# Gated graph layer: two additions leave GpSimd, the last scaling goes to ScalarE, and ScalarE's step gets another order

## Chip, core and metric

One Trainium2 chip, one of its cores. The metric is the device time of one execution in microseconds (us). Before the change the median of three runs is 4122.1 us (4112.38 to 4126.75).

## What is computed

Four graph layers on 50,000 nodes of 128 features, each as `x = layernorm(x + layer(x))`, over 62,500 edges (12,500 random ones, and one from each node to itself). The second layer, L1, is the gated one that the change touches:

```python
msg_e = nodes[edge_src] @ W_msg.T + b_msg
messages = segment_sum(msg_e, edge_dst)
msg = messages + mean(nodes, axis=0)
gi = msg @ w_ih.T + b_ih
gh = nodes @ w_hh.T + b_hh
r = sigmoid(i_r + h_r); z = sigmoid(i_z + h_z)
n = tanh(i_n + r * h_n)
h_next = (1 - z) * n + z * nodes
out = layer_norm(h_next, gamma, beta) + messages     # and outside: layernorm(nodes + out)
```

The first layer is a SAGE convolution with relu, the third one without, and the fourth three graph convolutions with gelu between them.

## The kernel before

The nodes are cut into 98 blocks of 512 (128 partitions x 4 rows x 128 features, one `[128, 512]` tile in f32). The program runs six phases one after the other: L0, L1, L2 and the three convolutions CV1, CV2, CV3. Before them come a preparation, in which VectorE, TensorE and ScalarE sort the edges into lists of rows to gather, and in each phase a short `spill` for the edges that don't fit. Each engine has its own program, written out by hand; `steps` (L432) runs a step function for each block number k, with the first and last steps unrolled and the middle as a loop over eight slots. In a step an engine works on several blocks at once, each at another point of its way: `j = k.back(n)` is the block n behind. `after(engine, stage, phase, block)` is a wait on that stage's semaphore; `.then_inc(stage[...])` says that it is done. So the order of the work on an engine is the order of the lines in its step function, and nothing else sets it.

The way of a block through L1, with the stage names: SyncE loads its own rows (`own`) and the spilled sums (`vt`); GpSimd gathers neighbour rows (L665). ScalarE scales the own rows (`scale_own`, L1148, into `so`). TensorE transposes `own` (L919), transposes and sums `so`, `vt` and the gathered rows (L921 to L929), and ScalarE evicts both banks (L1156 to `own_T`, L1158 to `gT`, stage `turned_out`). TensorE multiplies by `W_msg` (L947, stage `product`). VectorE adds the degree times `b_msg` (L1747, into `scaled`, stage `message`). TensorE turns the message (L971), ScalarE evicts it (L1197, to `u`). TensorE computes the gates (L955 to L964); ScalarE takes two sigmoids (L1187, L1191) and the tanh (L1168), VectorE the products between them (L1725, L1733), GpSimd `(old - new) * update` (L725, L728), VectorE adds the new state (L1768). TensorE turns it back (L940), ScalarE evicts it (L1164, to `state`). VectorE takes its statistics (L1530, L1537, L1546), GpSimd the power -0.5 (L686), VectorE the bias `nb` (L1551), ScalarE normalises (L1178). VectorE multiplies by gamma (L1739).

To that the residual is added. GpSimd has made it: own rows plus message (L715, stage `own_message`), and beta over that (L718, stage `own_ready`), both into `extra`. VectorE adds it (L1754, stage `residual`), takes statistics again, and after the second half of the same power operation it scales the block with four instructions (L1632 in `finish`, stage `result`); SyncE stores it.

The lags in L1: gates at k-3, tanh and its products at k-4, state at k-5, eviction of the state at k-6, first normalisation at k-7, residual at k-8, final scaling at k-9. The power of a step serves blocks k-7 and k-9 at once. Blocks own eight slots (R) for `own`, `own_T`, `extra`, and four (S) for the other tiles. `bank[0]` to `bank[3]` are each one PSUM bank used in turn by own rows, sums, product, and the turned message and state.

Of the kernel before, what the change touches and what calls it, by code (L numbers as in the profile page):

```python
# [5 lines left out]
ALU = mybir.AluOpType  # L6
# [61 lines left out]
    "own_ready": (L1, CV1),  # L68
# [55 lines left out]
def build(nc, x, src, dst, Wl, bl, Wr, br, W_msg, b_msg, w_ih, w_hh, b_ih, b_hh, gamma, beta,  # L124
          w_self, b_self, w_neigh, b_neigh, W1, b1, W2, b2, W3, b3, out):
    with ExitStack() as ctx:
# [36 lines left out]
        bias_parts = sb("bias_parts", [P, 5, A, D], BF16)  # L163
# [3 lines left out]
        BIAS = {L0: (0, bl_), L2: (1, bself_), CV1: (2, bc1_), CV2: (3, bc2_), CV3: (4, bc3_)}  # L167
# [88 lines left out]
        junk = sb("junk", [P, 2, HALF], BF16)  # L256
# [33 lines left out]
        junk_sq = sb("junk_sq", [P, 2, A, D], BF16)  # L290

# [162 lines left out]
        def _(sp):  # L454
# [11 lines left out]
            with nc.allow_non_contiguous_dma(reason="three numbers a partition, once"):  # L466
                sp.dma_start(gate_b[:, 0, :], b_ih.rearrange("(g p) -> p g", p=P)).then_inc(s_weights, 16)
                sp.dma_start(gate_b[:, 1, :], b_hh.rearrange("(g p) -> p g", p=P)).then_inc(s_weights, 16)

# [75 lines left out]
        def _(pool):  # L545
# [48 lines left out]
            pool.wait_ge(s_weights, 16 * 22)  # L594
# [110 lines left out]
            def dense_gru(n):  # L705
# [40 lines left out]
        def _(pe):  # L746
# [4 lines left out]
            pe.wait_ge(s_weights, 16 * 22)  # L751
# [161 lines left out]
            def dense_gru(k):  # L913
# [76 lines left out]
        def _(act):  # L990
# [161 lines left out]
            def dense_gru(k):  # L1152
                if k.exists():
# [4 lines left out]
                    nc.scalar.copy(gT[:, k.s3, :], bank[1][:, :]).then_inc(stage["turned_out"], 1)  # L1158
                j = k.back(6)
# [10 lines left out]
                j = k.back(7)  # L1170
                if j.exists():

                    after(act, "shifted1", L1, j)
                    after(act, "state_out", L1, j)
                    after(act, "result", L1, j.back(S))
# [647 lines left out]
```

## Time and profile before

| | |
|---|---|
| median of the runs | 4122.1 us |
| the profiled execution, its span | 4119.9 us, 4118.2 us |
| VectorE (DVE) busy | 3610.1 us, 88% |
| TensorE (PE) busy | 3247.2 us, 79% |
| ScalarE (ACT) busy | 2852.6 us, 69% |
| GpSimd (POOL) busy | 2418.2 us, 59% |
| mean granted TensorE clock | 0.936 of full |
| L1, start of the first own transpose (L919) to start of the last final scaling (L1632) | 1124.3 to 2278.0 us |

The profile is of one execution. Its shares are means over six phases and the preparation, so an engine at 88% may be full in one phase and half idle in another; stretches inside a phase tell more. The busy time of an instruction runs from its start to its end, so it holds the time in which it stands in the queue's front and is held back by another engine. Instructions of one engine overlap by some tens of nanoseconds, which is why the time from start to start is used for what one costs its engine.

### The profile page before, as it was taken

To read this page: it belongs to the slowest core of one execution; us is meant where nothing else is said; L and a number is where in the kernel's file an instruction comes from. 1 tells how busy PE (TensorE), PEld (TensorE's weight loads), DVE (VectorE), ACT (ScalarE), POOL (GpSimd) and SP (SyncE) were. 2 spreads that over 40 slices of the span, in tenths; PEclk is the share of its full clock that TensorE was granted. 3 is DMA by queue.
4 is the path that set the end of the run, shared out by engine and by line. 5 is a ranking of instruction groups with operands and counts; after the bars stand their busy time and mean duration, and the time that the engine had idled before them with its cause. 6 is when DMAs were issued, how large, how long until landed. Compare 5 with 4: busy or idle time off the path is not lost.

```text
span 4118.2 us, 102803 instructions
## 1 busy us (share of the span) xinstructions
PE 3247.2 (79%) x21790; PEld 2583.2 (63%) x21790; DVE 3610.1 (88%) x14851; ACT 2852.6 (69%) x9197; POOL 2418.2 (59%) x2623
## 2 busy tenths in 40 slices
PE   7659669999798888888886699977776578867776
PEld 2224359999665555555553588876666567756665
DVE  8988868888669999999999588878888789979998
ACT  8669759999655555555554477766666577757777
POOL 5000043444178888888886544428888688865552
PEclk9879879999899999999998899999999899989999
DMA  9400145555322222222220466647777689978886
GB/s 361 164 1 0 10 122 167 166 168 167 116 75 82 84 83 81 81 81 81 81 81 33 151 198 197 196 150 243 250 252 255 221 278 295 295 230 284 275 276 218
DMA packets 369034, 673.98 MB, mean 164 GB/s; under 512 B 66028, under 2 KB 70118, under 8 KB 368754
## 3 DMA queue, kind: packets, MB, share of 16 engines
q1 hardware_dynamic: 329746, 593.07, 43.2%
q0 software_dynamic: 39008, 78.21, 7.7%
q14 instruction: 229, 1.88, 0.1%
q8 instruction: 51, 0.84, 0.1%
HBM read 438.49 MB, written 232.57 MB: 163 GB/s over the span
## 4 chain that ended last, share of the span: by engine, by line
DVE 35%; PE 29%; issue 18%; POOL 8%; ACT 5%; DMA 3%; DVEq 2%; ACTq 0%; POOLq 0%; SPq 0%
DVE bn L1530 5%; PE bank L886 5%; POOL rows_in L665 5%; DVE arena L1632 5%; PE bank L884 4%; DVE arena L1522 3%; ACT arena L1072 3%; PE bank L764 3%; POOL pow_out L686 3%; DVE arena L1512 3%; PE bank L863 2%; PE bank L866 2%; DVE arena L1747 2%; PE bank L858 2%; DVE arena L1611 2%
## 5 line engine op out<-in xcount | busy, mean ns | idle before, releaser
L665 POOL DMA_INDIRECT rows_in<-y,idx_now x588 | 636.1, 1082 | 181.5 <-issue 95.8
L1063 ACT ACTIVATE arena<-bank,scale_all 128x128 f32<-128x128 f32 x1960 | 556.0, 370 | 200.4 <-PE bank L847 194.9
L847 PE MATMUL bank<-rows_in,arena 128*128 128x128 f32 x3920 | 546.6, 284 | 132.1 <-DMA rows_in<-y,idx_now 99.3
L847 PEld LDWEIGHTS bank<-rows_in,arena 128*128 128x128 f32 x3920 | 495.2, 198 | 152.9 <-issue 151.5
L686 POOL TENSOR_TENSOR pow_out<-pow_in,powers 128x4 f32<-128x4 f32 (+1 forms) x296 | 431.8, 1459 | 158.6 <-DVE pow_in L1546 118.6
L886 PE MATMUL bank<-straight,arena 128*128 128x128 f32 x3136 | 469.8, 278 | 0.0
L665 POOL DMA_INDIRECT rows_in<-x,idx_now x392 | 395.3, 1008 | 124.7 <-issue 80.7
L886 PEld LDWEIGHTS bank<-straight,arena 128*128 128x128 f32 x3136 | 438.3, 196 | 9.9
L1530 DVE BATCH_NORM_STATS2 bn<-arena 128x6 f32<-128x128 f32 x1960 | 424.1, 277 | 22.1 <-ACT arena L1114 11.5
L1512 DVE TENSOR_SCALAR arena<-iota_f,key_f 128x256 f32<-128x256 f16 x1176 | 367.1, 354 | 64.6 <-DMA spill_even<-over_sum,over_to 32.7
L863 PE MATMUL bank<-ident,arena 128*128 128x128 f32 x1960 | 306.6, 280 | 146.2 <-DVE arena L1522 146.2
L1072 ACT COPY arena<-bank 128x512 f32<-128x512 f32 x490 | 294.2, 600 | 175.0 <-PE bank L866 173.8
L1522 DVE SCALAR_TENSOR_TENSOR arena<-arena,own_g 128x128 f32<-128x128 f32 x1176 | 332.5, 343 | 80.0 <-issue 40.0
L658 POOL COPY idx_now<-gidx 128x2 int32 (+1 forms) x588 | 149.9, 255 | 413.3 <-PE bank L847 412.9
L1178 ACT ACTIVATE arena<-arena,nb,pow_out 128x128 f32<-128x128 f32 x392 | 161.5, 482 | 274.5 <-DVE nb L1551 274.5
L863 PEld LDWEIGHTS bank<-ident,arena 128*128 128x128 f32 x1960 | 229.3, 144 | 166.5 <-issue 83.5
L880 PE MATMUL bank<-bias_parts,ones_b 128*128 128x512 bf16 x490 | 191.8, 391 | 151.9 <-DVE arena L1600 80.4
L866 PE MATMUL bank<-ident,arena 128*128 128x128 f32 x1960 | 300.1, 277 | 0.0
L627 POOL DMA_INDIRECT over_rows<-in_x_dram,over_idx_now x1 | 1.2, 1200 | 458.9 <-DVE over_idx_now L1489 458.9
L1632 DVE TENSOR_SCALAR arena<-arena,pow_out,nb 128x128 f32<-128x128 f32 x392 | 268.9, 745 | 0.0
L1107 ACT ACTIVATE arena<-arena,nb,rs 128x128 f32<-128x128 f32 x588 | 248.0, 488 | 8.9 <-DVE nb L1551 8.9
L665 POOL DMA_INDIRECT rows_in<-in_x_dram,idx_now x196 | 197.2, 1006 | 79.1 <-POOL idx_now L658 39.8
(316 smaller groups left out, 9398.1 us busy)
## 6 DMA issues: line engine op xcount, KB each, us to landing
arena<-y SPq DMA_DIRECT2D x388, 256.0 KB
arena<-spill_even SPq DMA_DIRECT2D x294, 256.0 KB
arena<-spill_odd SPq DMA_DIRECT2D x294, 256.0 KB
y<-arena SPq DMA_DIRECT2D x291, 256.0 KB
x<-arena SPq DMA_DIRECT2D x194, 256.0 KB
arena<-x SPq DMA_DIRECT2D x194, 256.0 KB
spill_even<-arena SPq DMA_DIRECT2D x1, 25344.0 KB, 71.6
spill_odd<-arena SPq DMA_DIRECT2D x1, 25344.0 KB, 138.1
```

The costliest lines, as they stand in the source:

```text
L665: pool.indirect_dma_start(rows_in[:, k.slot, t, :], None, SOURCE[ph], bass.IndirectOffsetOnAxis(ap=idx_now[:, k.slot, t:t + 1], axis=0)).t ...
L686: pool.tensor_tensor(pow_out[:, j.slot, lo:hi], pow_in[:, j.slot, lo:hi], exponents[:, lo:hi], ALU.pow).then_inc(stage["powered"], 1)
L847: last = nc.tensor.matmul(sub(sum_bank(ph, k), a), hot_of(k, a // 2)[:, a % 2 * P:(a % 2 + 1) * P], rows_in[:, k.slot, a // 2, :], start=T ...
L863: nc.tensor.matmul(sub(into, a), sub(so[:, k.s3, :], a), ident[:, :], start=a == 0, stop=False, is_transpose=True, skip_group_check=True)
L866: last = nc.tensor.matmul(sub(into, a), sub(vt[:, k.s3, :], a), ident[:, :], start=False, stop=a == A - 1, is_transpose=True, skip_group_c ...
L886: last = nc.tensor.matmul(sub(into, a), sub(gT[:, k.s3, :], a), w_sum, start=False, stop=True, skip_group_check=True)
L1063: last = nc.scalar.activation(sub(u[:, k.s3, :], a), sub(sum_bank(ph, k), a), ACT.Copy, scale=scale_col(SCALE[ph][0], k, a))
L1072: nc.scalar.copy(gT[:, k.s3, :], turn_bank(ph, k)[:, :]).then_inc(stage["turned_out"], 1)
L1512: last = V.tensor_scalar(hot_of(k, t), iota_f[:, :], key_f[:, LIST[ph], bass.ds(k.b * 2 + t, 1)], None, ALU.is_equal)
L1522: last = V.scalar_tensor_tensor(out=sub(so[:, k.s3, :], a), in0=sub(own[:, k.slot, :], a), scalar=col(SCALE[ph][1], k, a), in1=sub(u[:, k. ...
L1530: last = V.bn_stats(bn6[:, k.slot, a, :], sub(rows, a))
L1632: last = V.tensor_scalar(sub(result_of(ph, k), a), sub(res_of(ph, k), a), rs_, nb[:, k.slot, a:a + 1], ALU.mult, ALU.add)
```

## The change

- The final scaling of a block in L1 (four instructions, stage `result`) is no longer on VectorE, but on ScalarE, at the end of its step.
- Own rows plus message (stage `own_message`) is made on VectorE, at block k-2, where GpSimd made it at k-3. VectorE's last addition waits for `own_message`.
- Beta is no longer added to `extra`. It is laid into the product's bank by a bf16 matmul of ones against a split beta (three bf16 parts), so it is in `message`. As the gates must not see it, beta is taken off the mean of the nodes, which enters their constants.
- ScalarE's step in L1 has a new order: the evictions, then `scale_own` of the next block, then the rest, and the first normalisation (block k-7) and the new scaling (block k-9) last.
- One DMA and one row of the bias split more in the preparation. `junk` becomes a view of `junk_sq`.

```diff
-    "own_ready": (L1, CV1),
+    "own_ready": (CV1,),
...
-        BIAS = {L0: (0, bl_), L2: (1, bself_), CV1: (2, bc1_), CV2: (3, bc2_), CV3: (4, bc3_)}
+        beta_col = sb("beta_col", [P, 1])
+        BIAS = {L0: (0, bl_), L2: (1, bself_), CV1: (2, bc1_), CV2: (3, bc2_), CV3: (4, bc3_), L1: (5, beta_)}
...
@@ GpSimd, dense_gru
-                j = k.back(3)
-                if j.exists():
-
-                    after(pool, "message", L1, j)
-                    after(pool, "residual", L1, j.back(R))
-                    pool.tensor_tensor(extra[:, j.slot, :], own[:, j.slot, :], scaled[:, j.s3, :],
-                                       ALU.add).then_inc(stage["own_message"], 1)
-                    after(pool, "own_message", L1, j)
-                    pool.tensor_tensor(v3(extra[:, j.slot, :]), v3(extra[:, j.slot, :]), each(beta_),
-                                       ALU.add).then_inc(stage["own_ready"], 1)
@@ TensorE, dense_gru
                     after(pe, "message", L1, j.back(1))
+                    nc.tensor.matmul(bank[2][:, :], ones_b[:, :], bias_parts[:, BIAS[L1][0], :, :].rearrange("p a d -> p (a d)"),
+                                     start=True, stop=False, skip_group_check=True)
                     for a in range(A):
                         last = nc.tensor.matmul(sub(bank[2], a), sub(gT[:, j.s3, :], a), weights_T[:, 0, :],
-                                                start=True, stop=True)
+                                                start=False, stop=True, skip_group_check=True)
@@ ScalarE, dense_gru
                     nc.scalar.copy(gT[:, k.s3, :], bank[1][:, :]).then_inc(stage["turned_out"], 1)
+                if k.back(-1).exists():
+                    scale_own(k.back(-1))
                 j = k.back(6)
...
-                j = k.back(7)
...
-                    last.then_inc(stage["normed1"], 1)
-                if k.back(-1).exists():
-                    scale_own(k.back(-1))
                 j = k.back(3)
...
                     nc.scalar.copy(u[:, j.s3, :], bank[3][:, :]).then_inc(stage["msg_out"], 1)
+                j = k.back(7)
...
+                    last.then_inc(stage["normed1"], 1)
+                j = k.back(9)
+                if j.exists():
+
+                    after(act, "shifted", L1, j)
+                    after_stores(act, L1, j.back(S))
+                    room = j.back(-PAIR[L1][1]).slot
+                    for a in range(A):
+                        last = nc.scalar.activation(sub(result_of(L1, j), a), sub(res[:, j.s3, :], a), ACT.Identity,
+                                                    bias=nb[:, j.slot, a:a + 1], scale=pow_out[:, room, A + a:A + a + 1])
+                    last.then_inc(stage["result"], 1)
@@ VectorE, dense_gru
                     variance_eps(L1, inner, mv_1, 0, "1")
+                j = k.back(2)
+                if j.exists():
+
+                    after(dve, "message", L1, j)
+                    after_loads(dve, L1, j)
+                    after(dve, "residual", L1, j.back(R))
+                    V.tensor_tensor(extra[:, j.slot, :], own[:, j.slot, :], scaled[:, j.s3, :],
+                                    ALU.add).then_inc(stage["own_message"], 1)
                 if outer.exists():
...
-                    after(dve, "own_ready", L1, j)
+                    after(dve, "own_message", L1, j)
                     V.tensor_tensor(res[:, j.s3, :], res[:, j.s3, :], extra[:, j.slot, :], ALU.add).then_inc(stage["residual"], 1)
...
-                if end.exists():
-                    finish(L1, end)
...
-                    V.tensor_copy(mean_col[:, :], bank[1][:, 0:1]).then_inc(s_mean, 1)
+                    V.tensor_tensor(mean_col[:, :], bank[1][:, 0:1], beta_col[:, :], ALU.subtract).then_inc(s_mean, 1)
```

The order on ScalarE, one step of L1, before. `bank` is what it evicts, `own_n` belongs to `scale_own`, `gate_c` to the sigmoids and the tanh, `nb,pow_out` to the normalisation:

```order
L1156 COPY arena<-bank 128x512 [waits old_less_new,turned]
L1158 COPY arena<-bank 128x512 [waits product]
L1164 COPY arena<-bank 128x512 [waits normed1,stats1,state_turned]
L1168 ACTIVATE arena<-arena,gate_c 128x512 [waits candidate_in]
L1178 ACTIVATE arena<-arena,nb,pow_out 128x128 [waits result,state_out,shifted1]
L1178 ACTIVATE arena<-arena,nb,pow_out 128x128 x3
L1148 ACTIVATE arena<-arena,own_n 128x128 [waits turned,loaded2]
L1148 ACTIVATE arena<-arena,own_n 128x128 x3
L1187 ACTIVATE arena<-bank,gate_c 128x512 [waits state,gates_rh]
L1191 ACTIVATE arena<-bank,gate_c 128x512 [waits kept,gates_zn]
L1197 COPY arena<-bank 128x512 [waits gates_zn,msg_turned]
```

and with the change (the lines have new numbers; L1142 is `scale_own`, L1189 the normalisation, L1199 the new scaling):

```order
L1150 COPY arena<-bank 128x512 [waits old_less_new,turned]
L1152 COPY arena<-bank 128x512 [waits product]
L1142 ACTIVATE arena<-arena,own_n 128x128 [waits turned,loaded3]
L1142 ACTIVATE arena<-arena,own_n 128x128 x3
L1160 COPY arena<-bank 128x512 [waits normed1,stats1,state_turned]
L1164 ACTIVATE arena<-arena,gate_c 128x512 [waits candidate_in]
L1170 ACTIVATE arena<-bank,gate_c 128x512 [waits state,gates_rh]
L1174 ACTIVATE arena<-bank,gate_c 128x512 [waits kept,gates_zn]
L1180 COPY arena<-bank 128x512 [waits gates_zn,msg_turned]
L1189 ACTIVATE arena<-arena,nb,pow_out 128x128 [waits result,state_out,shifted1]
L1189 ACTIVATE arena<-arena,nb,pow_out 128x128 x3
L1199 ACTIVATE arena<-arena,nb,pow_out 128x128 [waits stored5,shifted]
```

The scaling of the own rows has moved ahead of four other operations, and the normalisation, with its wait for `shifted1`, behind three.

The order on VectorE in L1, before, from the last addition of a step (L1754) to the variance of its second statistics (L1546):

```order
L1754 TENSOR_TENSOR arena<-arena 128x512 [waits own_ready,scaled1]
L1551 SCALAR_TENSOR_TENSOR nb<-mv,pow_out 128x4 [waits powered] x2
L1530 BN_STATS bn<-arena 128x6 [waits residual]
L1530 BN_STATS bn<-arena 128x6 x3
L1768 TENSOR_TENSOR arena<-arena 128x512 [waits kept]
L1537 BN_AGGR mv<-bn 128x2 [waits stats]
L1537 BN_AGGR mv<-bn 128x2 x3
L1632 TENSOR_SCALAR arena<-arena,pow_out,nb 128x128 [waits stored0,shifted]
L1632 TENSOR_SCALAR arena<-arena,pow_out,nb 128x128 x3
L1546 TENSOR_SCALAR pow_in<-mv 128x4 [waits aggr]
```

and with the change, from the new addition (L1746) on (L1751 is the product with gamma, L1759 the message, L1766 the last addition, L1555 `nb`, L1780 the state):

```order
L1746 TENSOR_TENSOR arena<-arena 128x512 [waits residual,loaded6,message]
L1751 TENSOR_TENSOR arena<-arena,rows_bc 128x512 [waits normed1]
L1759 SCALAR_TENSOR_TENSOR arena<-rows_bc,deg_d,bank 128x128 [waits msg_turned,own_message,product]
L1759 SCALAR_TENSOR_TENSOR arena<-rows_bc,deg_d,bank 128x128 x3
L1766 TENSOR_TENSOR arena<-arena 128x512 [waits own_message,scaled1]
L1555 SCALAR_TENSOR_TENSOR nb<-mv,pow_out 128x4 [waits powered] x2
L1534 BN_STATS bn<-arena 128x6 [waits residual]
L1534 BN_STATS bn<-arena 128x6 x3
L1780 TENSOR_TENSOR arena<-arena 128x512 [waits kept]
L1541 BN_AGGR mv<-bn 128x2 [waits stats]
L1541 BN_AGGR mv<-bn 128x2 x3
L1550 TENSOR_SCALAR pow_in<-mv 128x4 [waits aggr]
```

The four scalings between `BN_AGGR` and the variance are gone, and one addition of two tiles stands ahead of the product with gamma.

## Rows read from the trace of the kernel before

**Rows 1.** Busy time of each engine in three stretches of L1, columns in its first line.

```profile
core 0: us, PE busy (x) PEld busy (x) DVE busy (x) ACT busy (x) POOL busy (x), PEclk, DMA share, GB/s
1160.00:1200.00 40.00, 39.43 (x185) 25.23 (x183) 27.21 (x71) 23.55 (x52) 35.45 (x34) 1.00 0.22 60
1300.00:2000.00 700.00, 603.85 (x2717) 395.15 (x2716) 697.22 (x2156) 411.27 (x922) 601.79 (x493) 0.96 0.26 82
1709.20:1718.00 8.80, 8.79 (x37) 6.40 (x38) 8.69 (x28) 3.93 (x8) 6.78 (x7) 0.81 0.34 105
```

**Rows 2.** Waits, 1300 to 2000 us: waiter, releaser, us in total, times, longest.

```profile
ACT arena L1178 <- DVE nb L1551: 172.4, 61, 2.9
PE bank L919 <- ACT arena L1148: 96.1, 61, 2.2
```

**Rows 3.** Timeline of one step: start us, us, engine, line, operation, [idle before, releaser].

```profile
1696.91 2.87 DVE L1632 TENSOR_SCALAR arena<-arena,pow_out,nb 128x128 f32<-128x128 f32 x4
...
1697.89 0.66 PE L919 MATMUL bank<-ident,arena 128*128 128x128 f32 x4 [2.02 <-ACT arena L1148]
...
1699.25 1.03 PE L929 MATMUL bank<-arena,rows_in 128*128 128x256 f32 x4
...
1699.70 0.16 DVE L1546 TENSOR_SCALAR pow_in<-mv 128x4 f32<-128x4 f32 x1
...
1702.71 0.72 ACT L1168 ACTIVATE arena<-arena,gate_c 128x512 f32<-128x512 f32 x1 [0.82 <-DVE arena L1733]
...
1702.84 2.05 POOL L686 TENSOR_TENSOR pow_out<-pow_in,powers 128x8 f32<-128x8 f32 x1 [1.04 <-DVE pow_in L1546]
...
1704.30 0.68 DVE L1754 TENSOR_TENSOR arena<-arena 128x512 f32<-128x512 f32 x1
...
1704.87 1.25 POOL L715 TENSOR_TENSOR arena<-arena 128x512 f32<-128x512 f32 x1
...
1704.92 1.30 DVE L1551 SCALAR_TENSOR_TENSOR nb<-mv,pow_out 128x4 f32<-128x4 f32 x2
...
1706.20 1.27 POOL L718 TENSOR_TENSOR arena<-arena,rows_bc 128x512 f32<-128x512 f32 x1
1706.34 1.65 ACT L1178 ACTIVATE arena<-arena,nb,pow_out 128x128 f32<-128x128 f32 x4 [2.91 <-DVE nb L1551]
...
1706.93 1.09 DVE L1768 TENSOR_TENSOR arena<-arena 128x512 f32<-128x512 f32 x1
...
1708.23 2.86 DVE L1632 TENSOR_SCALAR arena<-arena,pow_out,nb 128x128 f32<-128x128 f32 x4
```

**Rows 4.** Line L971, 1225 to 2200 us: count, ns min/median/max, first and last start.

```profile
L971 PE MATMUL bank<-ident,arena x344: 272/273/273, 1229.2 to 2197.9; 128*128 128x128 f32 x172
```

**Rows 5.** Timeline of VectorE in the drain of L1.

```profile
2240.52 2.85 DVE L1632 TENSOR_SCALAR arena<-arena,pow_out,nb 128x128 f32<-128x128 f32 x4
...
2251.25 1.08 DVE L1632 TENSOR_SCALAR arena<-arena,pow_out,nb 128x128 f32<-128x128 f32 x4
...
2256.03 0.23 DVE L1551 SCALAR_TENSOR_TENSOR nb<-mv,pow_out 128x4 f32<-128x4 f32 x2 [0.80 <-POOL pow_out L686]
...
2256.96 0.67 DVE L1768 TENSOR_TENSOR arena<-arena 128x512 f32<-128x512 f32 x1
```

**Rows 6.** Line L1512 on VectorE in L1, min/median/max ns.

```profile
L1512 DVE TENSOR_SCALAR arena<-iota_f,key_f x196: 324/340/1427, 1121.5 to 2190.1; 128x256 f32<-128x256 f16 x196
```

**Rows 7.** Timeline of TensorE around a bias matmul of a convolution.

```profile
3304.01 0.38 PE L880 MATMUL bank<-bias_parts,ones_b 128*128 128x512 bf16 x1 [1.05 <-DVE arena L1600]
3304.22 1.05 PE L886 MATMUL bank<-straight,arena 128*128 128x128 f32 x8
```

**Rows 8.** Timeline of TensorE in the ramp, its last transposes of two steps.

```profile
1180.60 0.60 PE L971 MATMUL bank<-ident,arena 128*128 128x128 f32 x4
...
1189.70 0.60 PE L971 MATMUL bank<-ident,arena 128*128 128x128 f32 x4
```

**Rows 9.** The page's group of GpSimd's first gather, idle time before it last.

```profile
L627 POOL DMA_INDIRECT over_rows<-in_x_dram,over_idx_now x1 | 1.2, 1200 | 458.9 <-DVE over_idx_now L1489 458.9
```

More of the change, by code:

```diff
@@ L162, in build @@
         bl_, br_, bmsg_, gamma_, beta_, bself_, bneigh_, bc1_, bc2_, bc3_ = range(10)
-        bias_parts = sb("bias_parts", [P, 5, A, D], BF16)
+        bias_parts = sb("bias_parts", [P, 6, A, D], BF16)
         gate_b = sb("gate_b", [P, 2, 3])
@@ L255, in build @@
         row_n = sb("row_n", [P, 3])
-        junk = sb("junk", [P, 2, HALF], BF16)
         over_key_f = sb("over_key_f", [P, 1])
@@ L290, in build @@
         junk_sq = sb("junk_sq", [P, 2, A, D], BF16)
+        junk = junk_sq.rearrange("p t a d -> p t (a d)")
         bank = [ctx.enter_context(nc.psum_tensor(f"bank{i}", [P, BLK], F32)) for i in range(8)]
@@ L468, in _ @@
                 sp.dma_start(gate_b[:, 1, :], b_hh.rearrange("(g p) -> p g", p=P)).then_inc(s_weights, 16)
+                sp.dma_start(beta_col[:, :], beta.rearrange("(g p) -> p g", p=P)).then_inc(s_weights, 16)
             sp.wait_ge(s_zero_tile, 1)
@@ L593, in _ @@
             pool.wait_ge(s_const, 1)
-            pool.wait_ge(s_weights, 16 * 22)
+            pool.wait_ge(s_weights, 16 * 23)
             pool.wait_ge(s_weights_out, 1)
@@ L750, in _ @@
             nc.tensor.transpose(bank[7][0:1, 0:P], row_n[:, 0:1], ident[:, :]).then_inc(s_row_turned, 1)
-            pe.wait_ge(s_weights, 16 * 22)
+            pe.wait_ge(s_weights, 16 * 23)
             for i in range(9):
@@ L1169, in dense_gru @@
                                          ).then_inc(stage["candidate"], 1)
-                j = k.back(7)
[L1171 to L1175, printed above, removed]
-                    room = j.back(-PAIR[L1][0]).slot
-                    for a in range(A):
-                        last = nc.scalar.activation(sub(res[:, j.s3, :], a), sub(state[:, j.s3, :], a), ACT.Identity,
-                                                    bias=nb_1[:, j.slot, a:a + 1], scale=pow_out[:, room, a:a + 1])
-                    last.then_inc(stage["normed1"], 1)
-                if k.back(-1).exists():
-                    scale_own(k.back(-1))
                 j = k.back(3)
@@ L1197, in dense_gru @@
                     nc.scalar.copy(u[:, j.s3, :], bank[3][:, :]).then_inc(stage["msg_out"], 1)
+                j = k.back(7)
+                if j.exists():
+                    after(act, "shifted1", L1, j)
+                    after(act, "state_out", L1, j)
+                    after(act, "result", L1, j.back(S))
+                    room = j.back(-PAIR[L1][0]).slot
+                    for a in range(A):
+                        last = nc.scalar.activation(sub(res[:, j.s3, :], a), sub(state[:, j.s3, :], a), ACT.Identity,
+                                                    bias=nb_1[:, j.slot, a:a + 1], scale=pow_out[:, room, a:a + 1])
+                    last.then_inc(stage["normed1"], 1)
[4 more added lines that the diff above has]
+                    room = j.back(-PAIR[L1][1]).slot
+                    for a in range(A):
+                        last = nc.scalar.activation(sub(result_of(L1, j), a), sub(res[:, j.s3, :], a), ACT.Identity,
+                                                    bias=nb[:, j.slot, a:a + 1], scale=pow_out[:, room, A + a:A + a + 1])
+                    last.then_inc(stage["result"], 1)
             act.wait_ge(s_roots, 1)
@@ L1735, in dense_gru @@
                     variance_eps(L1, inner, mv_1, 0, "1")
+                j = k.back(2)
+                if j.exists():
+                    after(dve, "message", L1, j)
[3 more added lines that the diff above has]
+                                    ALU.add).then_inc(stage["own_message"], 1)
                 if outer.exists():
```

## The prediction

> **What bounds the kernel now.** I read the page first for the shares, then the stretches by engine, then the waits, the timeline of one step, and last single lines. All that the change touches runs in the gated layer; its steady part fills the window from 1300 to 2000 us. There VectorE is busy 697.2 of 700 us, ScalarE 411.3, GpSimd 601.8, TensorE 603.9 at a granted clock of 0.96 [rows 1]. VectorE never pauses, so the layer is bound by its queue. The two longest waits belong to others: ScalarE stands 172.4 us for the bias `nb` of its normalisation, and TensorE 96.1 us for ScalarE to scale the next block's own rows [rows 2].
>
> One step is read from where a line starts again: the final scaling L1632 begins at 1696.91 and at 1708.23 us [rows 3], 11.3 us apart. Over the stage, TensorE's last transposes of a step, L971, begin at 1229.2 us for the first and 2197.9 us for the last of 344/4 = 86 groups [rows 4]: 968.7/85 = **11.40 us a step**, the number that the change has to lower.
>
> The 11.3 us of VectorE are not all work. The pair of small operations L1551 takes 1.30 us while GpSimd's L715 runs beside it, and 0.23 us in the drain without it; the addition L1768 takes 1.09 against 0.67; the four scalings L1632 take 2.87 against 1.08 [rows 3, 5]. That is 1.07 + 0.42 + 1.79 = 3.3 us a step in which VectorE stands behind a 128x512 addition, subtraction or multiplication of GpSimd. Of those GpSimd has four a step, and two of them go.
>
> **VectorE after the change.** It loses L1632: from its start to the next line's start is 1699.70 - 1696.91 = 2.79 us [rows 3]. It gains one 128x512 addition of two SBUF tiles, own rows plus message; the like addition L1754 holds it from 1704.30 to 1704.92, 0.62 us [rows 3]. The last addition reads its operand one semaphore earlier, at no cost. 11.32 - 2.79 + 0.62 = 9.15 us. This keeps the stalls of L1551 and L1768: their blockers L715 and L718 are gone, but GpSimd's next operations, L725 and L728, need only the tanh, which begins at 1702.71 and takes 0.72 us, before the power L686 ends at 1704.89 [rows 3]. So they move up into the freed places. Bounds: with no stall 9.15 - 1.07 - 0.42 = 7.66. With both GpSimd operations each stopping VectorE as long as it was ever seen, 1.09 us (L1512, 1427 against a median of 340 ns [rows 6]), 7.66 + 2.18 = 9.84. I take 9.15, by the rows nearest to it.
>
> **TensorE after the change.** It gains one bf16 matmul 128x512 that lays beta under the message product. In another layer the same form starts at 3304.01, the next matmul at 3304.22 [rows 7]: 0.21 us a step. What TensorE needs without waiting shows in the ramp, before VectorE is loaded: L971 starts at 1180.60 and again at 1189.70 [rows 8], 9.10 us with the clock at 1.00 [rows 1]. 9.10 + 0.21 = 9.31 us. The wait of 2.02 us before L919 for the own rows' scaling [rows 3] should go: ScalarE now scales right behind its evictions, not behind the normalisation that waits for `nb`. Next it could be late for the eviction of `state`, which shares a bank with the turned message of L971, and for `message` from VectorE. L971 stands at the end of TensorE's step, while ScalarE evicts `state` right behind the scaling of the own rows, and VectorE starts on `message` as soon as its product is there, so both have most of a step and I cost them at nothing. If that cover goes, each late microsecond is one of the step.
>
> **ScalarE after the change.** It gains four scalings 128x128; the same form as L1178 takes 1.65 us for four [rows 3]. Its step is 411.3/700 x 11.4 = 6.7 us busy, so 8.3 after. The normalisation, moved last, issues the same four instructions; queued behind it now are the new scaling and then the next step's evictions. Between the end of the message copy and the next `own_T` copy stand 2 x 1.6 = 3.2 us, while TensorE takes 2.4 us for the transposes and sums that those copies wait for (from L919 at 1697.89 to the end of L929 at 1700.28 [rows 3]). The copies start a microsecond late, but TensorE reads `gT` and overwrites the banks only a step later. Cost nothing. For stores, the result leaves in the same step as before.
>
> **GpSimd after the change.** It loses 1.25 + 1.27 us (L715, L718) [rows 3] of 601.8/700 x 11.4 = 9.8: 7.3 us. The new addition on VectorE can hold back the power operation by its own 0.6 us. VectorE has its addition, L1739, the four of L1747 and L1754 to do before it needs the powers, about 2.9 us, and the power takes 2.05. I cost it at nothing; its worst is some 0.2 us a step on an engine with as much to spare. The gathers move past nothing.
>
> **Once only.** One row more of bias is split on GpSimd, which then idles 458.9 us before its first gather [rows 9]: hidden. One small DMA more on SyncE's queue before the weights are complete: bounds 0 and 2 us, I take 1. `mean` minus beta replaces a copy: nothing.
>
> **The sum.** The three engines need 9.31 (TensorE), 9.15 (VectorE), 8.3 (ScalarE). The largest decides; since the first two lie so close and each waits for the other somewhere, I add 0.14 us and take 9.45 us a step. 85 x (11.40 - 9.45) = 166 us. The ramp gains what its last three steps were over 9.45 and loses 0.2 in the others: nothing. In the drain five steps of 2251.25 - 2240.52 = 10.73 us [rows 5] are VectorE's and lose 2.17 each: 11 us. Less 1 for the DMA: 176. The profiled execution took 4119.9 us, so 3944; the median of the runs shown, 4122.1, lies 2 above, so **3946 us**. A measurement of this kernel tells about 0.3%, 12 us, from no change.
>
> **Rivals.**
> *VectorE stays the bound.* L725 and L728 stop it for the full 2.18 us: 9.84 a step, 85 x 1.56 = 133, and 4 in the drain: 3986 us. For it: an f16 comparison, L1512, was stopped too [rows 6], so there are more places to be caught. Against: TensorE would then pause, which shifts the places and gives VectorE slack. Chance 0.16.
>
> *The power holds VectorE.* The power operation can now slip in between the new addition and L1739. If it stopped VectorE as the large ones do, up to 2.05 us, and I take 1.6 since part of its row is time in which it waits itself, that would come on top of 9.15: 10.75 us, 85 x 0.65 = 55, so 4067. Against it stands L1754, which begins at 1704.30 inside the power (1702.84 to 1704.89) and takes an undisturbed 0.68 us [rows 3]. Chance 0.04. This is what the Trainium skill, page "SBUF — State Buffer", section "SBUF: two separate sides", would give: a VectorE operation with two SBUF inputs and a GpSimd operation that reads SBUF exclude one another, and the first keeps the shared port pair for its whole instruction. By that rule the new VectorE addition is of the kind that contends. The trace agrees for L715 and L718, and not for the power.
>
> *ScalarE keeps its wait.* It idles 172.4/61 = 2.8 us a step for `nb` [rows 2]. If it waits so at the end of its step too, it needs 8.3 + 2.8 = 11.1 us: 85 x 0.3 + 2, so about 4095, still just faster. Against: `nb` is written 1.5 us behind L1747, and the normalisation now comes after both sigmoids and the message copy. Chance 0.05.
>
> *The clock drops in every step: slower.* TensorE's clock falls now and then behind its pause; such a stretch shows 0.81 over 8.8 us [rows 1], which costs 0.19 x 8.8 = 1.7 us, though over 700 us it is 0.96, a drop in about every fourth step. If the new order makes TensorE wait once a step on ScalarE, whose evictions now come behind two normalisations, and each wait is followed by a drop, a step is 9.31 + 1.7 + the wait. It is slower from a wait of 0.4 us; at today's 2.0 it is 13.0, +1.6 x 85 = +137, 4259 us. Against: waits of 2 us are there today with few drops. Chance 0.03.
>
> *It does nothing.* The three engines gain room but some chain across steps holds 11.4 us: 4122. Nothing in the rows shows such a chain, VectorE never waits. Chance 0.02.
>
> **The numbers.** The forecast, steps of 9.31 to 9.6 us, has 0.70 and alone spans 3934 to 3960. To hold 8 in 10 the range takes in VectorE as the bound and its sum's errors upward, and a ramp and drain somewhat shorter than I count: 3925 to 3995. Faster: 0.70 + 0.16 + 0.04 + 0.05 = 0.95; within 0.3%: 0.02; slower: 0.03.
>
> **What would show it.** L971 groups 9.3 to 9.6 us apart; TensorE without a wait before L919 and at a clock near 1.00 in 1300 to 2000 us; VectorE waiting for the product before its four message operations; L1551 and L1768 still stretched, now beside L725 and L728; ScalarE about 88% busy. Wrong if VectorE is still at 99%, if TensorE waits for ScalarE, or if the time between L971 groups is over 9.9 us.

## The result, and the profile after

The changed kernel takes **4003.1 us** (median of 4 runs, 4001.2 to 4008.2) against 4123.9 for the kernel before beside it: ratio 0.9714, interval [0.9701, 0.9726]. That is 120.8 us faster, where 176 were forecast; the range ended 8 us lower, at 3995. The profiled run took 4004.4 us, its span is 4002.5; the kernel before was profiled in a run 4 us below its median, so the two spans shown next differ by 115.7.

Cut at the starts of GpSimd's overflow gathers, one ahead of each layer, the two spans come apart like this (columns as in [rows 1]). The kernel before:

```profile
533.50:1112.00 578.50, 522.41 (x4413) 500.23 (x4413) 469.00 (x2369) 495.59 (x1864) 224.62 (x299) 0.96 0.51 157
1112.00:2283.40 1171.40, 966.57 (x4321) 631.15 (x4321) 1106.34 (x3441) 657.88 (x1472) 962.84 (x792) 0.93 0.24 77
2283.40:2772.90 489.50, 432.08 (x3629) 410.17 (x3629) 379.69 (x1871) 348.66 (x982) 225.72 (x300) 0.97 0.61 184
2772.90:3247.90 475.00, 327.39 (x2453) 304.91 (x2453) 410.96 (x1675) 319.56 (x1374) 383.85 (x399) 0.90 0.74 245
3247.90:3671.80 423.90, 318.24 (x2453) 288.91 (x2453) 373.50 (x1577) 311.91 (x1374) 350.64 (x399) 0.95 0.85 272
3671.80:4118.20 446.40, 307.81 (x2452) 284.84 (x2452) 400.88 (x1960) 329.28 (x982) 217.90 (x298) 0.96 0.80 258
```

The changed kernel, with the steady stretch of L1 as a last line:

```profile
534.50:1111.20 576.70, 508.83 (x4364) 497.54 (x4413) 467.77 (x2363) 495.46 (x1864) 226.49 (x298) 0.97 0.51 157
1111.20:2109.30 998.10, 927.33 (x4370) 610.88 (x4419) 915.20 (x3154) 794.47 (x1864) 724.63 (x596) 0.97 0.29 91
2109.30:2601.40 492.10, 423.27 (x3580) 412.31 (x3629) 380.24 (x1871) 348.78 (x982) 222.89 (x301) 0.96 0.61 183
2601.40:3095.90 494.50, 315.68 (x2404) 302.31 (x2453) 411.37 (x1675) 319.99 (x1374) 394.76 (x399) 0.89 0.71 236
3095.90:3519.20 423.30, 315.59 (x2405) 293.90 (x2453) 372.33 (x1577) 312.44 (x1374) 349.70 (x399) 0.94 0.86 273
3519.20:4002.50 483.30, 321.58 (x2403) 303.41 (x2452) 401.67 (x1960) 328.90 (x982) 216.80 (x298) 0.91 0.73 239
1300.00:2000.00 700.00, 684.56 (x3256) 450.29 (x3291) 678.83 (x2327) 589.32 (x1389) 546.44 (x439) 1.00 0.31 97
```

From top to bottom: L0, L1, L2, CV1, CV2, CV3. **L1 gave 173.3 us, near the 176 of the forecast. CV1, whose code the change does not touch, lost 19.5, and CV3 36.9**; the preparation, L0, L2 and CV2 moved by 1.2 together. In CV3 VectorE has the same 1960 instructions and the same 401 us of work in both; what grew is its idle time.

L1 first. The line numbers have moved: L965 is the old L971, L1555 the old L1551, L1780 the old L1768, L717 and L720 the old L725 and L728. The groups of L965 in the steady part, the longest waits from 1300 to 2000 us, and parts of one step, in this order:

```profile
L965 PE MATMUL bank<-ident,arena x356: 272/273/273, 1227.0 to 2063.8; 128*128 128x128 f32 x178
```

```profile
ACT arena L1174 <- PE bank L958: 98.9, 74, 1.7
POOL pow_out L688 <- DVE pow_in L1550: 79.6, 61, 3.4
```

```profile
1707.86 1.30 DVE L1555 SCALAR_TENSOR_TENSOR nb<-mv,pow_out 128x4 f32<-128x4 f32 x2
...
1709.15 0.60 PE L911 MATMUL bank<-ident,arena 128*128 128x128 f32 x4
...
1709.87 1.10 DVE L1780 TENSOR_TENSOR arena<-arena 128x512 f32<-128x512 f32 x1
...
1718.45 0.60 PE L911 MATMUL bank<-ident,arena 128*128 128x128 f32 x4
```

356/4 = 89 groups, (2063.8 - 1227.0)/88 = 9.51 us a step ([rows 4]: 11.40). Most steps are 9.30 us (L911 to L911 above): TensorE is busy 98% at full clock, and of the waits of [rows 2] the second is gone and the first is down to 6.1 us. ScalarE now waits for TensorE instead.

Now CV3. VectorE's waits there, the kernel before (3710 to 4095 us) and then the changed one (3550 to 3980): waiter, releaser, us in total, times, longest.

```profile
DVE arena L1611 <- issue: 3.2, 20, 0.2
```

```profile
DVE arena L1526 <- issue: 34.1, 9, 4.0
DVE arena L1615 <- issue: 2.8, 18, 0.2
```

Nine times VectorE stands still for 3.8 us with no releaser, once in each turn of the loop of eight steps, ahead of the first L1526 of the turn, where the loop begins. One such place in the timeline, a normal step ahead of it and one behind:

```profile
3624.82 1.12 DVE L1526 SCALAR_TENSOR_TENSOR arena<-arena,own_g 128x128 f32<-128x128 f32 x4
...
3629.07 1.12 DVE L1526 SCALAR_TENSOR_TENSOR arena<-arena,own_g 128x128 f32<-128x128 f32 x4
...
3637.33 1.14 DVE L1526 SCALAR_TENSOR_TENSOR arena<-arena,own_g 128x128 f32<-128x128 f32 x4 [3.72 <-issue]
...
3641.65 1.12 DVE L1526 SCALAR_TENSOR_TENSOR arena<-arena,own_g 128x128 f32<-128x128 f32 x4
```

What the DMA queues did in the two windows (queue, kind, packets, MB, share), the kernel before and then the changed one:

```profile
q14 instruction: 7, 0.06, 0.0%
```

```profile
q14 instruction: 54, 0.44, 0.3%
```

Queue 14 carries code: 0.44 MB / 54 = 8 KB a packet. I take a packet for a block of 128 instructions of VectorE; that is an assumption, which the counts below bear out. Some five packets a turn arrive in the changed kernel, hardly any in the kernel before. The stalls have counterparts in the kernel before: in CV1, nine of 4.25 us at L1522, 38.2 us in all. The page of the kernel before already hinted at it, in the group of L1522: of 80.0 us idle 40.0 were put down to "issue".

CV1 of the changed kernel stalls twice a turn. One turn:

```profile
2800.12 0.89 DVE L1526 SCALAR_TENSOR_TENSOR arena<-arena,own_g 128x128 f32<-128x128 f32 x3 [3.05 <-issue]
...
2803.22 0.35 DVE L1526 SCALAR_TENSOR_TENSOR arena<-arena,own_g 128x128 f32<-128x128 f32 x1 [2.21 <-issue]
```

**Theory A**: at the end of a turn VectorE branches back to the loop's start (the back edge), and the fetch of the instructions there costs time or not by where in VectorE's stream the loop begins. The change made VectorE's stream 94 instructions shorter up to the end of L1 (the last scaling of each step that is written out and what it issues, less the addition), so every later loop moved. **Theory B**: the moved tiles in memory, or what L1 hands over, slow CV1 and CV3.

### The profile page after: what moved, and what is told of

The parts are those of the page before. It is cut to its first block, busy times and chain, and to the rows that moved or that the text cites. A ratio compares the mean times of both kernels' runs of the same rounds, so it can differ in the third digit from the quotient of the medians.

```text
span 4002.5 us, 102665 instructions
## 1 busy us (share of the span) xinstructions
PE 3184.9 (80%) x21595; PEld 2583.7 (65%) x21888; DVE 3418.8 (85%) x14557; ACT 2990.3 (75%) x9589; POOL 2197.1 (55%) x2448
## 4 chain that ended last, share of the span: by engine, by line
PE 31%; DVE 31%; issue 19%; POOL 9%; ACT 4%; DMA 3%; DVEq 3%; ACTq 0%; SPq 0%; POOLq 0%
POOL rows_in L667 5%; DVE bn L1534 4%; PE bank L876 4%; PE bank L878 4%; DVE arena L1526 4%; ACT arena L1066 3%; POOL pow_out L688 3%; DVE arena L1516 3%; PE bank L756 3%; PE bank L855 2%; PE bank L858 2%; DVE arena L1615 2%; PE bank L850 2%; DVE junk_sq L1340 2%; DVE mv L1541 2%
## 5 line engine op out<-in xcount | busy, mean ns | idle before, releaser
L688 POOL TENSOR_TENSOR pow_out<-pow_in,powers 128x4 f32<-128x4 f32 (+1 forms) x296 | 470.4, 1589 | 170.8 <-DVE pow_in L1550 121.2
L1066 ACT COPY arena<-bank 128x512 f32<-128x512 f32 x490 | 293.9, 600 | 232.7 <-PE bank L858 230.8
L855 PE MATMUL bank<-ident,arena 128*128 128x128 f32 x1960 | 311.8, 283 | 176.7 <-DVE arena L1526 176.5
L1526 DVE SCALAR_TENSOR_TENSOR arena<-arena,own_g 128x128 f32<-128x128 f32 x1176 | 332.4, 342 | 124.3 <-issue 84.6
L660 POOL COPY idx_now<-gidx 128x2 int32 (+1 forms) x588 | 174.8, 298 | 453.6 <-PE bank L839 452.9
L855 PEld LDWEIGHTS bank<-ident,arena 128*128 128x128 f32 x1960 | 234.1, 146 | 195.0 <-issue 119.6
L858 PE MATMUL bank<-ident,arena 128*128 128x128 f32 x1960 | 305.4, 280 | 0.0
L858 PEld LDWEIGHTS bank<-ident,arena 128*128 128x128 f32 x1960 | 240.2, 146 | 0.0
L1065 ACT COPY arena<-bank 128x512 f32<-128x512 f32 x196 | 114.7, 585 | 163.8 <-PE bank L858 163.8
L1604 DVE SCALAR_TENSOR_TENSOR arena<-bank,nrm_inv,arena 128x128 f32<-128x128 f32 x784 | 218.5, 338 | 0.1
```

The source lines that it names most:

```text
L688: pool.tensor_tensor(pow_out[:, j.slot, lo:hi], pow_in[:, j.slot, lo:hi], exponents[:, lo:hi], ALU.pow).then_inc(stage["powered"], 1)
L855: nc.tensor.matmul(sub(into, a), sub(so[:, k.s3, :], a), ident[:, :], start=a == 0, stop=False, is_transpose=True, skip_group_check=True)
L858: last = nc.tensor.matmul(sub(into, a), sub(vt[:, k.s3, :], a), ident[:, :], start=False, stop=a == A - 1, is_transpose=True, skip_group_c ...
L1066: nc.scalar.copy(gT[:, k.s3, :], turn_bank(ph, k)[:, :]).then_inc(stage["turned_out"], 1)
L1526: last = V.scalar_tensor_tensor(out=sub(so[:, k.s3, :], a), in0=sub(own[:, k.slot, :], a), scalar=col(SCALE[ph][1], k, a), in1=sub(u[:, k. ...
```

## The experiments

### Moving loops without changing work

The tool is a number of waits on a semaphore that was raised long ago, in VectorE's code for the overflow ahead of a layer, where VectorE idles. Two waits make one instruction of about 0.1 us (94 of them took 9.5 us). For 94 ahead of L2, in the changed kernel:

```diff
                     V.tensor_copy(over_to[:, :], over_pick[:, 2:3]).then_inc(over_matched, 1)
+                    for _ in range(2 * {2: 94}.get(ph, 0)):
+                        dve.wait_ge(s_lists, 1)
                     dve.wait_ge(over_added, c * 16 + 16)
```

The same with `{2: 34}` in the kernel before, and with `{0: 89}` and `{0: 89, 2: 5}` in the changed one.

**after_pad94_L2**, the later loops of the changed kernel back in their old places:

> The changed kernel with 94 more instructions in VectorE's stream (waits on a semaphore that has long been raised), in the spill ahead of L2, where VectorE idles: the stalled loops of CV1 and CV3 lie again where they lay in the kernel before; nothing that computes differs, and no tile moves. Theory A (VectorE's instruction fetch behind the back edge of a loop, decided by where in the stream the loop begins): CV3 back from 483.3 to about 446 us, CV1 from 494.5 to about 475, the whole at 4003 - 56 = 3947 us, and instruction fetches on queue 14 back from 275 to about 230. Theory B (the changed tiles in memory, or what L1 hands over, slow CV1 and CV3): 4003 us, CV3 at 483 and CV1 at 494.

3940.7 us, ratio to before 0.9567 [0.9553, 0.9580]. CV1 476.3, CV3 447.1. Its CV3, first line, and its code packets there:

```profile
3498.00:3944.00 446.00, 305.26 (x2403) 285.37 (x2452) 400.20 (x1960) 329.29 (x982) 217.93 (x298) 0.96 0.80 259
```

```profile
q14 instruction: 13, 0.11, 0.1%
```

**before_pad34_L2**, the kernel before with those two loops in the changed kernel's places:

> The kernel before with 34 more instructions in VectorE's stream at the same place: its loops of CV1 and CV3 begin at the places, counted in blocks of 128 instructions, that they have in the changed kernel. Theory A: CV3 from 446.4 to about 483 us, CV1 from 475.0 to about 494, the whole 4122 + 56 = about 4178 us. Theory B: 4122 us, within 0.3%.

4176.3 us, 1.0141 [1.0121, 1.0162]. CV1 495.5, CV3 486.5:

```profile
3689.00:4175.00 486.00, 320.94 (x2403) 302.86 (x2452) 401.55 (x1960) 329.49 (x982) 217.03 (x298) 0.90 0.73 238
```

```profile
q14 instruction: 56, 0.46, 0.3%
```

**before_layout**, the changed kernel's tiles in the kernel before:

```diff
+        beta_col = sb("beta_col", [P, 1])
-        bias_parts = sb("bias_parts", [P, 5, A, D], BF16)
+        bias_parts = sb("bias_parts", [P, 6, A, D], BF16)
-        junk = sb("junk", [P, 2, HALF], BF16)
+        junk = junk_sq.rearrange("p t a d -> p t (a d)")
```

> The kernel before with the changed kernel's tiles in memory alone (one more column, six pieces of bias for five, the junk tile laid into another), no instruction stream longer than by the one or two that fill them. Theory A: 4122 us within 0.3%, CV1 475 and CV3 446. Theory B, in its form that the tiles' places slow the transfers: CV1 and CV3 up by 20 and 37 us, about 4178 us.

4117.9 us, 1.0000 [0.9985, 1.0014], CV1 475.7, CV3 445.3. So the tiles' places do not slow them. Nor does what L1 hands over: after_pad94_L2 hands over the same and is fast. Theory B is out. Instructions that compute nothing give the changed kernel 62 us back (56 had been lost), and cost the kernel before 56. With the loops behind L1 at the same places the change is worth 4120.6 - 3940.7 = **180 us**.

**after_pad89_L0**, every loop behind the first shifted:

> The changed kernel with 89 such waits in the spill ahead of L0, so that every later loop of VectorE begins 89 instructions further: by theory A, with loops kept while they touch at most three blocks of 128, the stalls go in L0 (about 35 us), in L1 (about 17), in CV1 (49, those that the kernel before had too included) and in CV3 (34): 4003 - 135 = about 3868 us, between 3855 and 3900, and fetches on queue 14 fall from 275 to under 100. If the place matters but not by this count of blocks: anywhere between 3940 and 4010. Theory B: 4003 us.

3956.9 us, 0.9607 [0.9594, 0.9621], where about 3868 were expected: the fetches went where they should, the time only in part. The loops, by length, by the instruction within a block of 128 at which each begins, and by the blocks it touches when counted from the start of the stream as built:

```
loop, length      before        changed       + 89 ahead of L0
L0,  297          113, 4 blocks 113, 4        74, 3
L1,  400/380      68, 4         41, 4         2, 3
L2,  261          80, 3         114, 3        75, 3
CV1, 301          84, 4         118, 4        79, 3
CV2, 271          114, 4        20, 3         109, 3
CV3, 303          60, 3         94, 4         55, 3
code packets, L0 to CV3
                  60 64 11 59 13 12   60 63 13 59 12 57   16 23 13 14 11 13
```

A loop in three blocks gets 11 to 23 packets in its layer, one in four 56 to 64, but for CV2 of the kernel before, whose fourth block is entered by a single instruction, its branch; CV1 there enters its fourth by one too, and fetches. So the edge is known to within some five instructions and no better. Counted in all fourteen kernels, six loops each, this holds without another exception: 11 to 23 packets with three blocks, 56 to 64 with four, and 72 in the one loop that touches five. In the CV1 turn shown above, the second stall stands ahead of instruction 10 of the loop, by this count the first of the next block (118 + 10 = 128).

Packets alone are no stall. L1 of the kernel before gets 64 of them, and VectorE has no idle time put down to issue there (busy 697.22 of 700 us); why they cost nothing there is open. In the changed kernel the same layer has 16.6 us of it, 8 times. What the fetches cost differs:

- L0 kept its 577 us, though some 34 us of VectorE's stalls went. TensorE is its busiest engine (277.6 of 300 us from 700 to 1000, at full clock; VectorE 258.8), so VectorE had the room.
- L1 went from 998.1 to 974.4: without fetches every step is 9.30 to 9.31 us.
- CV3 went to 446.8.
- **CV1 went up, from 494.5 to 508.6, without a single stall.**

### Why CV1 without stalls is slower

One step of CV1 in after_pad89_L0, and the start of the next L1571; GpSimd's power and the VectorE lines around it:

```profile
2637.20 1.13 DVE L1528 SCALAR_TENSOR_TENSOR arena<-arena,own_g 128x128 f32<-128x128 f32 x4
...
2637.59 2.16 POOL L688 TENSOR_TENSOR pow_out<-pow_in,powers 128x4 f32<-128x4 f32 x1
...
2638.25 0.61 DVE L1518 TENSOR_SCALAR arena<-iota_f,key_f 128x256 f32<-128x256 f16 x2
...
2639.78 0.17 DVE L1571 TENSOR_SCALAR nrm_e<-pow_out 128x4 f32<-128x4 f32 x1 [0.93 <-POOL pow_out L688]
...
2644.96 0.17 DVE L1571 TENSOR_SCALAR nrm_e<-pow_out 128x4 f32<-128x4 f32 x1 [0.94 <-POOL pow_out L688]
```

The same lines in the kernel before:

```profile
2828.51 1.18 POOL L686 TENSOR_TENSOR pow_out<-pow_in,powers 128x4 f32<-128x4 f32 x1
...
2830.12 1.13 DVE L1522 SCALAR_TENSOR_TENSOR arena<-arena,own_g 128x128 f32<-128x128 f32 x4
...
2831.16 0.61 DVE L1512 TENSOR_SCALAR arena<-iota_f,key_f 128x256 f32<-128x256 f16 x2
...
2831.69 0.17 DVE L1565 TENSOR_SCALAR nrm_e<-pow_out 128x4 f32<-128x4 f32 x1
...
2832.64 1.16 POOL L686 TENSOR_TENSOR pow_out<-pow_in,powers 128x4 f32<-128x4 f32 x1
```

Between its operations GpSimd idles only some 0.5 us a step in both, all of it around its gathers. Where its power meets VectorE's comparison (L1518, the f16 operation) it takes 2.16 us, and VectorE then waits 0.93 for it: 5.2 us a step. Where it is done ahead of the comparison it takes 1.18, VectorE waits for nothing, and a step is 4.13 us. That the comparison is what lengthens the power is read from such rows; no run removes it. This is **theory C**: two phases in which the two engines can lock, and a pause of VectorE lets GpSimd get ahead. In after_pad89_L0 six steps of each turn are slow and two fast. Five runs on it, **after_pad89_L0_5_L2** first:

> The changed kernel with 89 waits in the spill ahead of L0 and 5 in the one ahead of L2: L1 lies where it lay with 89 alone (974 us, no fetch behind its back edge), CV1 lies 84 into a block of 128, as in the kernel before and in the run with 94 ahead of L2 (475 and 476 us), CV3 lies 60. Theory C (CV1 without its fetch stall runs GpSimd's power in a bad phase to VectorE, 5.2 us in six steps of eight, and the stall of 4.3 us once a turn throws it into the good phase, 4.1 us): CV1 back from 508.6 to 476, the whole 3957 - 33 = 3924 us. Theory D (a longer stream or the 89 waits slow CV1 by themselves): CV1 stays at about 508, 3957 us.

3927.1 us, 0.9539 [0.9523, 0.9555], CV1 474.9 with its 59 packets back: a fetch stall of some 4.3 us a turn is the cheaper state.

The next two give VectorE one single delay as CV1 fills. **after_pad89_45_delay**:

```diff
             def match(ph, k):
 
+                for _ in range(2 * 30 if ph == CV1 and isinstance(k.b, int) and k.b == 4 else 0):
+                    dve.wait_ge(s_lists, 1)
```

> As after_pad89_L0, with 45 waits ahead of L2 and 30 waits, 0.098 us each, once in VectorE's stream as CV1 fills (at its comparison for block 4): 2.9 us of delay for VectorE, one time, and no loop from L1 on lies where it must fetch. Theory C: one delay of 2 us or more puts GpSimd's power ahead of VectorE for good; all steps of CV1 take 4.1 us, CV1 = 508.6 - 97 x 0.75 = about 437 us, and the whole 3957 - 71 = about 3886 us. Rival: the phase is not stable, or GpSimd falls back into the bad one within a turn: CV1 at 480 to 511, the whole 3930 to 3960 us.

3958.3 us, 0.9615 [0.9599, 0.9631], CV1 510.4: a miss. After two fast steps the slow ones came, in the old pattern. In **after_late_delay** it is 20 waits at block 13:

> As after_pad89_45_delay, but with one delay of 20 waits (2.0 us) later in the fill of CV1, at VectorE's comparison for block 13, when GpSimd's power already runs and the bad phase (power 2.9 us behind L1571) has set in; 60 waits ahead of L2. If the good phase (power 0.95 us behind L1571, as in every step of the kernel before) holds by itself once it is reached: CV1 about 437 us, the whole about 3886 us. If it holds only until the end of a turn of eight steps, as two steps of eight in the last run suggest: CV1 about 500 to 510, the whole about 3955 us. I hold the second for likelier, 2 to 1.

3959.6 us, 0.9607 [0.9591, 0.9623], CV1 510.2. One push does not hold.

**after_turn_delay** has 20 in every turn, at the comparison (`not isinstance(k.b, int) and k.slot == 0`):

> The same with 20 waits (2.0 us) once in every turn of CV1's loop, at the comparison of its first slot, in place of the single delay. Theory C: a delay of VectorE once a turn keeps GpSimd's power in the good phase, as the fetch stall of 4.3 us does by accident; a turn takes 8 x 4.13 + 2.0 = 35.1 us against 41.9 without delay and 37.3 with the fetch stall: CV1 at 475 - 9 x 2.2 = about 455 us, the whole at about 3905 us. Rival (what helps is the pause in fetching or the DMA queues' rest, not VectorE's delay): CV1 at 508 + 9 x 2 = 526 us, the whole about 3975 us.

3943.5 us, 0.9570 [0.9551, 0.9589], CV1 493.6, between the two theories' numbers. Half of the steps take 5.3 us and half 4.1, two and two in turn: a pause at the comparison only half does it. **after_turn_delay_own** puts it where the fetch stall stood:

```diff
             def add_own(ph, k):
 
+                for _ in range(2 * 25 if ph == CV1 and not isinstance(k.b, int) and k.slot == R - 1 else 0):
+                    dve.wait_ge(s_lists, 1)
                 after_loads(dve, ph, k)
```

> As after_turn_delay, but with 25 waits (2.45 us) at the head of each turn of CV1's loop, ahead of the addition L1530, which is where the fetch stall of 4.3 us stands in the kernel before. If that place is what makes a delay put GpSimd's power ahead of VectorE, all other steps take 4.1 us: CV1 = 475 - 9 x 1.85 = about 458 us, the whole about 3908 us. If a delay has to be longer than 2.5 us to do it: the 5.3-us steps stay in part, CV1 490 to 510 us, the whole 3940 to 3960 us. If the fetch itself (not the pause of VectorE) did it: about 508 + 22 = 530.

**3908.8 us** (3906.5 to 3911.1), ratio 0.9479 [0.9463, 0.9495], the fastest of all: 212 us under the kernel before and 94 under the changed one. CV1 459.5 us with 13 code packets, so it is the pause that helps and not the fetch. What VectorE still waited for between 2620 and 3020 us:

```profile
DVE arena L1530 <- issue: 18.2, 10, 1.9
DVE nrm_e L1573 <- POOL pow_out L688: 5.6, 6, 0.9
```

In after_pad89_L0 the wait for the power was 61.7 us, 66 times (2620 to 3060 us). A turn is now one step of 6.1 us and seven of 4.1 to 4.2.

### The parts of the change in L1

The step is read from ScalarE's scaling of the own rows between 1290 and 2010 us: 11.38 us before, 9.56 in the changed kernel, 9.31 there without fetches.

**after_scaling_on_vector** undoes the last scaling's move (the four activations go, VectorE calls `finish(L1, end)` again behind `mean_variance(L1, outer, bn6, mv)`):

> The changed kernel with the last scaling back on VectorE: what remains of the change is GpSimd's two additions gone and ScalarE's order. By the prediction's terms VectorE needs 9.15 + 1.08 us, and each of GpSimd's L717 and L720 may stop a scaling too, by up to 1 us: 10.2 to 11.2 us a step, so VectorE-bound; L1 at 998 + 88 x 0.9 to 1.7 = 1080 to 1150 us. If GpSimd's additions were what cost VectorE its time: about 10.2. The later loops lie at 24, 28, 58 and 4 into a block, so CV3 at 446 and CV1 without fetches, by theory C at either 437 or 508. Rival (TensorE bounds L1 whatever VectorE does): L1 at 998.

4108.6 us, 0.9971 [0.9960, 0.9982]; L1 1122.4, step 10.95, CV3 446.5, CV1 510.7.

**before_scalar_part** is the kernel before with ScalarE's part alone; GpSimd keeps its two additions:

> The kernel before with ScalarE's part alone: the last scaling on ScalarE, its own-rows scaling early and the normalisation last, while GpSimd keeps its two additions. VectorE 9.15 - 0.62 = 8.5 us, with 1.8 more if GpSimd's third and fourth operation stop something every step 10.3; GpSimd 9.8 us of work; TensorE 9.10. The largest: 9.8 to 10.3 us a step, L1 at 1171 - 85 x (11.4 - 10.05) = about 1057 us (1035 to 1080). Rival (the two additions on GpSimd were harmless, all gain is ScalarE's): 9.3 us a step, L1 at about 995. Later loops at 41, 45, 75 and 21 into a block: CV3 446, CV1 437 or 508.

4051.3 us, 0.9833 [0.9816, 0.9849]; L1 1070.5, step 10.46. GpSimd, 1300 to 2000 us, by line:

```profile
L725 POOL TENSOR_TENSOR arena<-arena 128x512 f32<-128x512 f32 x67 | 115.5, 1723 | 0.0
...
L718 POOL TENSOR_TENSOR arena<-arena,rows_bc 128x512 f32<-128x512 f32 x67 | 85.2, 1272 | 5.2
L715 POOL TENSOR_TENSOR arena<-arena 128x512 f32<-128x512 f32 x67 | 84.6, 1262 | 0.0
```

The two additions alone are 2.5 us of GpSimd's step, and it was busy 627.93 of 700 us. VectorE's loop touches four blocks here, and in this run the fetches stall it:

```profile
DVE arena L1522 <- issue: 33.1, 7, 5.0
```

**after_old_scalar_order** is the changed kernel with the normalisation and the own rows' scaling behind the tanh again:

> The changed kernel with ScalarE's old order: normalisation and own-rows scaling behind the tanh, the new scaling last. VectorE and GpSimd as in the changed kernel. By the prediction TensorE's wait for the own rows' scaling (2.0 us a step in the kernel before) and ScalarE's wait for nb (2.8 us) come back: 8.3 + 2.8 = 11.1 us a step for ScalarE, L1 at 998 + 88 x 1.6 = about 1135, at least 1050 us. Rival (nb is early now that VectorE is relieved, and the order is worth nothing): L1 at 998 us. The other phases as in the changed kernel: CV1 494, CV3 483.

4071.2 us, 0.9883 [0.9864, 0.9902]; L1 1055.6, step 10.21. Its longest waits, both of [rows 2] back, at 2.2 and 0.7 us a time:

```profile
ACT arena L1172 <- DVE nb L1555: 146.6, 68, 3.5
...
PE bank L911 <- ACT arena L1142: 46.2, 69, 2.0
```

So of 11.38 - 9.56 = 1.82 us a step, GpSimd's part with the order gives 0.43 alone, ScalarE's part with the order 0.92 alone, and the order is worth 0.65 on top of the other two. None of them stands for the whole. These shares are not clean, because VectorE's fetch stalls are in the steps too: none before, 0.23 us a step in the changed kernel (16.6 us over 73 steps), 0.22 in after_old_scalar_order, 0.32 in after_scaling_on_vector (20.7 us, five blocks), and 0.49 in before_scalar_part (33.1 us over 67 steps). By these numbers ScalarE's part without them may be worth up to 0.92 + 0.49 = 1.4 us, an estimate; no run has it at a place without fetches.

## Why the prediction was right and wrong

**L1, right.** 166 + 11 us were forecast for L1 and its drain, 173.3 came, for the reasons given; at equal places of the later loops the whole was worth 180 against 176. By steps:

- *TensorE's floor*, 9.10 + 0.21 = 9.31 us: measured 9.30 to 9.31 in every step without fetches; in after_pad89_L0 TensorE is busy 698.06 of 700 us at clock 1.00. VectorE's wait for the product, a sign that was named, is 1.7 us in the changed kernel and 14.9 there.
- *VectorE*, 9.15: busy 678.83/700 x 9.56 = 9.27. L1555 (1.30) and L1780 (1.10) stayed stretched, beside L717 and L720, as forecast.
- *ScalarE*, 8.3: 589.32/700 x 9.56 = 8.05. Its wait for `nb` fell from 172.4 to 6.1 us, and TensorE's for the own rows went. The run with the old order shows that the order did this, though it costs 0.65 us and not the 1.6 that I put on it before that run.
- *GpSimd*, 7.3: 7.5. The power grew from 2.03 to 2.39 us on average, more than the 0.2 that I gave as its worst; GpSimd had the room.
- *The 0.14 us on top* were 0.25, and not for the reason given (engines that wait for each other). It was the fetch behind the back edge: 88 x 0.25 = 22 of the 24 us that L1 lost to it. That 9.45 came so close to 9.51 is partly luck.

**The sum, wrong.** The step that failed is "The sum". It adds what L1, its drain and one DMA gain to the rest of the kernel as it was. CV1 and CV3 were counted at nothing, without a word on what keeps them. They cost 19.5 + 36.9 = 56 us, since L1's shorter VectorE code moved their loops, CV3's from three blocks into four, and CV1's from one stall a turn to two. No rival named anything outside L1. Both hints were there before: the lengths of the two streams, and the unexplained "issue" idle time at L1522, the line where the loops of the convolutions begin.

**The rivals.** VectorE as the bound, the power holding VectorE, ScalarE's wait and the clock all stayed away: VectorE waits for others in L1 only through the fetch and a few us, and TensorE's clock was 1.00 over the window. The time landed nearer to "VectorE stays the bound" (3986) than to the forecast, for none of its reasons.

On the cause, the Trainium skill, page "Runtime: NRT & Kernel Launch", section "Instruction fetch mechanics", says that an engine's instruction memory is refilled ahead in sequence, and that a taken branch to code outside the window held forces a fetch before execution goes on. The traces agree as far as they go: the first stall of a turn stands at the loop's first instructions, with code packets beside it, though in L1 of the kernel before the packets cost nothing. The Trainium skill gives, in that section, blocks of 16 KiB, two of them held; VectorE's packets here are 8 KB, and a loop of 380 instructions in three such blocks ran without fetching in every turn (23 packets in all of L1) while one of 303 in four did not (57 in CV3). Here the measured size decides where a loop fits.

## What to carry to other kernels

Removing instructions moves everything behind them on that engine. Before costing untouched layers at nothing, count where each loop begins in the engine's stream, in blocks of the size that the code packets show, before and after; and when a layer without an edit changes its time, look at the "issue" idle time right behind the back edge and at the code queue's packets. Waits that never wait, put where the engine idles, move loops for free. And where two engines are both nearly full, removing a stall can leave them in a worse phase: test the step lengths, not the stall's length.

## What the runs showed of the hardware

- A VectorE loop of 261 to 380 instructions drew next to no code when it lay within three blocks of 128 instructions. Over four it drew about five 8-KB packets a turn and stood still at fixed places behind the branch (on average 3.8 us in CV3, 4.25 in CV1, 2.1 in L1 of the changed kernel and 4.7 in that of before_scalar_part, 2.6 and 1.2 in L0), but not at all in L1 of the kernel before. In CV1 of the changed kernel two stalls, 2.9 and 2.5 us, replaced one. Why three blocks and not four was not settled: a fourth that is filled ahead with the code behind the loop would explain it, and nothing here shows that.
- GpSimd's power on 128x4 took 1.18 us when VectorE's comparison came only after its end, and 2.16 when VectorE's comparison (f16 to f32, one tensor input) came in its span, though the power had begun 0.66 us earlier; the comparison took 0.61 in both.
- Without a pause, CV1 of after_pad89_L0 goes through both phases in every turn, six slow steps and two fast, and a single push as it fills changes nothing in that. That a delay ahead of L1530 works fully and one ahead of the comparison only in every other stretch is measured; why is open.
